# Softmax exponentials read straight from PSUM with a bias, one step earlier

## The diff under test

The subtraction of the maximum from the 128x256 scores into `sh` is removed. VectorE instead computes a 128x4 `bias`, minus the maximum times the inverse norm, in the same place of its list. The exponentials read the scores in PSUM with that bias, the same scale and the same sum. On ScalarE they move from unit n-1 in step n, ahead of `ln_square`, to unit n in step n, behind it. The scores of unit n+1 on TensorE now wait for the exponentials of unit n where they waited for its subtraction.

```diff
--- before.py
+++ after.py
@@ -178,7 +178,7 @@
         rn = sb("rn", [P, R4, 8])
         rn_lo = sb("rn_lo", [P, R4, 4], BF16)
         peak = sb("peak", [P, R2, 4])
-        sh = sb("sh", [P, R3, COLS])
+        bias = sb("bias", [P, R2, 4])
         pe_ = sb("pe", [P, R3, COLS])
         total = sb("total", [P, R3, 4])
         rtotal = sb("rtotal", [P, R2, 4])
@@ -257,7 +257,7 @@
         swapped = q_k("swapped"); cosined = q_k("cosined"); sined = q_k("sined"); rotsum = q_k("rotsum")
         sumsq = sem("sumsq"); floored = sem("floored"); lognorm = sem("lognorm"); rnorm = sem("rnorm")
         rn_parts = sem("rn_parts"); spread_norm = sem("spread_norm"); keys_ready = sem("keys_ready")
-        scored = sem("scored"); peaks = sem("peaks"); shifted = sem("shifted"); exps = sem("exps")
+        scored = sem("scored"); peaks = sem("peaks"); biased = sem("biased"); exps = sem("exps")
         recips = sem("recips"); normed = sem("normed"); probs = sem("probs"); turned = sem("turned")
         v_proj = sem("v_proj"); v_raw = sem("v_raw"); v_parts = sem("v_parts")
         v_moved = [sem(f"v_moved_{i}") for i in range(V_RING)]
@@ -573,7 +573,7 @@
                 pe.wait_ge(rotsum[0], n + 1)
                 if n:
 
-                    pe.wait_ge(shifted, n)
+                    pe.wait_ge(exps, n)
                 if n < FILLED:
                     keep_clock(B_S, 2)
                 for h in range(2):
@@ -800,16 +800,15 @@
 
             def exponents(n):
 
-                act.wait_ge(shifted, n + 1)
-                act.wait_ge(rnorm, n + 1)
+                act.wait_ge(biased, n + 1)
                 if n >= R3:
                     act.wait_ge(normed, n - R3 + 1)
                 for h in range(2):
                     for j in range(2):
                         i = 2 * h + j
                         cols = slice(i * 2 * WIN, (i + 1) * 2 * WIN)
-                        last = act.activation(pe_[:, n % R3, cols], sh[:, n % R3, cols], ACT.Exp,
-                                              scale=rn[:, n % R4, 2 * j + h:2 * j + h + 1], accum_out=total[:, n % R3, i:i + 1])
+                        last = act.activation(pe_[:, n % R3, cols], PS[:, B_S + h, j * 2 * WIN:(j + 1) * 2 * WIN], ACT.Exp,
+                                              bias=bias[:, n % R2, i:i + 1], scale=rn[:, n % R4, 2 * j + h:2 * j + h + 1], accum_out=total[:, n % R3, i:i + 1])
                 last.then_inc(exps, 1)
 
             def copy_values(n):
@@ -888,8 +887,8 @@
                 chunk(step, 3, ln_rstd)
                 chunk(step, 5, next_tokens)
                 unit(step, -3, keep_heads, 1)
-                unit(step, -1, exponents)
                 chunk(step, 2, ln_square)
+                unit(step, 0, exponents)
                 unit(step, 1, copy_values)
                 next_rotary(step, 4)
                 unit(step, -2, keep_heads, 0)
@@ -1049,12 +1048,14 @@
                 dve.wait_ge(scored, n + 1)
                 dve.tensor_reduce(peaks_of(n), raw, AX_X, ALU.max).then_inc(peaks, 1)
 
-            def shift(n):
+            def bias_of_peaks(n):
                 dve.wait_ge(peaks, n + 1)
-                if n >= R3:
-                    dve.wait_ge(exps, n - R3 + 1)
-                dve.tensor_tensor(sh[:, n % R3, :].rearrange("p (h j k) -> p h j k", h=2, j=2), raw,
-                                  peaks_of(n).unsqueeze(3).to_broadcast([P, 2, 2, 2 * WIN]), ALU.subtract).then_inc(shifted, 1)
+                dve.wait_ge(rnorm, n + 1)
+                if n >= R2:
+                    dve.wait_ge(exps, n - R2 + 1)
+                dve.scalar_tensor_tensor(out=bias[:, n % R2, :].rearrange("p (h j) -> p h j", h=2), in0=peaks_of(n), scalar=-1.0,
+                                         in1=rn[:, n % R4, 0:4].rearrange("p (j h) -> p h j", h=2),
+                                         op0=ALU.mult, op1=ALU.mult).then_inc(biased, 1)
 
             def invert_sums(n):
                 dve.wait_ge(exps, n + 1)
@@ -1126,7 +1127,7 @@
                 chunk(step, 3, ln_scale)
                 unit(step, -1, invert_sums)
                 chunk(step, 3, ln_shift)
-                unit(step, 0, shift)
+                unit(step, 0, bias_of_peaks)
                 unit(step, -1, divide)
                 chunk(step, 4, next_x)
                 unit(step, 3, swap, 1)
```

## What the kernel has to compute

```python
x = layernorm(x + sparse_attention(x))          # 16 heads of 8, only once
y = x
for i in range(6):
    h = shift_tokens(y)
    q, k, v = split(h @ Wqkv[i], 3)             # 16 heads of 64
    q = l2norm(q) * q_scale[i];  k = l2norm(k) * k_scale[i]
    q = rotary(q);  k = rotary_inverse_scale(k)
    sim = q @ k.T * 8.0                         # windows of 32 queries, 64 keys
    attn = softmax(where(mask, -inf, sim))
    y = y + (attn @ v) @ Wo[i]
    y = y + (a * gelu(gate)) @ W2[i] + b2[i]    # a, gate from layernorm(shift_tokens(y)) @ W1[i] + b1[i]
x = layernorm(x + y)
```

## Where the time went without the edit

| what | value |
|---|---|
| time, median of 3 (lowest to highest) | 497.96 us (491.41 to 498.12) |
| span of the profiled core (slowest of 8) | 490.1 us (others 478.2 to 487.1) |
| TensorE matmul busy | 441.3 us, 90% |
| VectorE busy | 398.7 us, 81% |
| ScalarE busy | 386.1 us, 79% |
| GpSimd busy | 280.9 us, 57% |

### One profiled run, no edit

The page is one execution under the profiler, slowest core; times in us unless marked ns, Lnnn a source line. Parts: engine busy times, 40 slices in busy tenths (PEclk is TensorE's granted clock), DMA queues, the critical chain, the costliest instruction groups (busy, mean ns, idle before and its releaser), DMA issues.

```text
span 490.1 us, 23304 instructions; the slowest of 8 cores (478.2 to 490.1 us)
## 1 busy us (share of the span) xinstructions
PE 441.3 (90%) x8768; PEld 348.7 (71%) x8782; DVE 398.7 (81%) x1424; ACT 386.1 (79%) x1562; POOL 280.9 (57%) x430
## 2 busy tenths in 40 slices
PE   9898889999999989999989889898898989898884
PEld 4566566777878767877777767677776868777663
DVE  2664799899899966697999899998999698999622
ACT  3576368798889956877898898989899698988844
POOL 0500579666587754475876587775877565666100
PEclk9665688888888875595999999999999699999777
DMA  7700022140112230121130222311212310001000
GB/s 167 226 2 1 1 68 74 57 129 28 55 57 58 60 106 20 28 62 52 56 130 28 58 67 58 113 58 42 75 56 61 107 30 25 24 25 31 21 1 16
DMA packets 22863, 28.60 MB, mean 58 GB/s; under 512 B 4192, under 2 KB 20960, under 8 KB 22752
## 3 DMA queue, kind: packets, MB, share of 16 engines
q1 hardware_dynamic: 22752, 27.10, 19.1%
HBM read 18.24 MB, written 0.20 MB: 38 GB/s over the span
## 4 chain that ended last, share of the span: by engine, by line
PE 61%; ACT 17%; DVE 11%; issue 9%; DMA 1%; SPq 1%; DVEq 0%; POOL 0%; ACTq 0%
PE PS L616 12%; PE PS L634 9%; PE PS L521 7%; PE PS L534 6%; ACT L863 5%; PE PS L564 4%; ACT heads L836 3%; PE PS L658 3%; PE PS L587 3%; PE PS L665 3%; PE PS L549 2%; PE PS L390 2%; DVE rt L1015 2%; ACT sq L786 2%; ACT pe L811 2%
## 5 line engine op out<-in xcount | busy, mean ns | idle before, releaser
L1174 POOL TENSOR_TENSOR rsum<-rt 128x256 f32<-128x256 f32 (+1 forms) x144 | 100.4, 717 | 70.0 <-DVE rt L1015 36.6
L1162 POOL TENSOR_TENSOR sq_lo<-sq 128x256 bf16<-128x256 f32 (+1 forms) x144 | 91.1, 641 | 57.1 <-ACT sq L786 56.0
L811 ACT ACTIVATE pe<-sh,rn 128x64 f32<-128x64 f32 x288 | 96.7, 337 | 1.8
L836 ACT ACTIVATE heads<-PS 64x128 f32<-64x128 f32 (+1 forms) x288 | 75.3, 261 | 17.6 <-PE PS L616 13.5
L616 PE MATMUL PS<-pT,v_before 32*128 32x64 bf16 x1584 | 77.8, 197 | 4.7 <-ACT heads L836 4.2
L616 PEld LDWEIGHTS PS<-pT,v_before 32*128 32x128 bf16 x1584 | 59.3, 96 | 27.1 <-issue 15.2
L616 PE MATMUL PS<-pT,v_own 32*128 32x64 bf16 x1584 | 76.9, 195 | 0.0
L786 ACT ACTIVATE sq<-PS 128x256 f32<-128x256 f32 (+1 forms) x144 | 52.8, 368 | 26.3 <-PE PS L521 24.2
L521 PE MATMUL PS<-xs,w_qkv 128*128 128x128 bf16 (+1 forms) x864 | 73.1, 228 | 0.3
L616 PEld LDWEIGHTS PS<-pT,v_own 32*128 32x128 bf16 x1584 | 62.1, 98 | 0.0
L1004 DVE STREAM_SHUFFLE partner<-PS 128x256 f32<-128x256 f32 (+1 forms) x144 | 60.8, 422 | 0.0
(11 more groups left out here) (116 smaller groups left out, 972.9 us busy)
## 6 DMA issues: line engine op xcount, KB each, us to landing
w_qkv<-in_w_qkv SPq DMA_DIRECT2D x48, 192.0 KB, 2.8
v_before<-v_own SPq DMA_DIRECT2D x72, 96.0 KB, 2.0
wo<-in_wo SPq DMA_DIRECT2D x6, 512.0 KB, 4.6
w<-in_w SPq DMA_DIRECT2D x6, 384.0 KB, 5.0
v_before<-v_own SPq DMA_DIRECT2D x48, 32.0 KB, 1.9
w<-in_w SPq DMA_DIRECT2D x6, 192.0 KB, 5.2
rot<-in_rot SPq DMA_DIRECT2D x1, 768.0 KB, 6.5
wq_a_sb<-in_wq_a SPq DMA_DIRECT2D x1, 256.0 KB, 3.1
```

What stands on the lines that cost most here:

```text
L811: last = act.activation(pe_[:, n % R3, cols], sh[:, n % R3, cols], ACT.Exp, scale=rn[:, n % R4, 2 * j + h:2 * j + h + 1], accum_out=total[ ...
L836: last = act.activation(dst[:, g:], src[:, g:], ACT.Copy)
L1162: pool.tensor_tensor(pairs_of(sq_lo[:, n % R3, c, :])[:, :, u:], pairs_of(words)[:, :, u:], pairs_of(part(words, HIGH))[:, :, u:], ALU.sub ...
L1174: pool.tensor_tensor(pairs_of(rsum[:, n % R4, c, :])[:, :, u:], turned_by(0), turned_by(1), ALU.add).then_inc(rotsum[c], 1)
```

## Forecast, written ahead of the run

VectorE and ScalarE were taken to share the limit at 5.6 us a step; a ring through both makes it 7.6, and 2.0 us over 71 steps is 142, taken as 138: 498 + 138 = 636 us, range 600 to 665.

## On the chip

Slower: a run takes 47.1% more time than it did.

The change makes the kernel 1.471 times as slow (95% interval 1.4589 to 1.4831): 728.13 us (727.94 to 731.27, 4 runs) against 497.52 us. The prediction, 636 us with a range of 600 to 665, had the direction and the ring through ScalarE and VectorE, and missed the size by 92 us.

The account below looks back on a forecast made before the run.

Parts of the forecast that it names:

- the ring through ScalarE and VectorE: VectorE's bias, then ScalarE's exponentials, copy and squares, then VectorE's swap up to the next bias: 7.6 us a step, not 5.6.
- the place of the exponentials: On ScalarE, exponentials n wait for the same step's bias, with copy, heads and squares of n+3 behind them: 138 us more.
- The ring through VectorE: ScalarE 1.46 and 1.23 us, VectorE 4.18 plus 0.15, two hand-overs 0.1: 7.1 us before extra work.
- LayerNorm work: VectorE's hid row of 0.75 us and its like, every fourth step inside the ring: about 0.35 us added.
- rotary scaling: Extra work on ScalarE inside the ring: 0.15 us added.
- the 4 us that the prediction took off for overlaps: In the first steps of each layer's masked windows a few 2.0 us losses overlap: 142 us taken as 138.
- TensorE, which must restart after the copy, fits inside that ring: TensorE's restart after ScalarE's copy of the values was claimed to fit inside the 7.6 us ring, with no time added.
- the exponentials' own price: ScalarE's exponentials were left at their old price, since the bytes they read do not grow.
- The saving on VectorE: A 0.41 us subtraction goes, a product of 0.15 us comes: 0.26 us in 72 steps, 19 us saved.
- The other side: VectorE's queue so late that squares arrive before it asks, ring never binds: 479 us; faster by over 2% given 0.04.

## Review

### Why the prediction was right in direction and 92 us short

**The main cause of the 231 us is the place of the exponentials, as predicted.** The exponentials of unit n moved into the step that makes their bias, ahead of ScalarE's copy of the values and of the squares of unit n+3, which TensorE and VectorE need before they can get on to the next bias. With nothing but that move, subtraction and SBUF operands kept, the kernel takes 745.2 us against 491.9 of the kernel before; the changed kernel takes 728.1. So the move by itself is enough for the whole loss. A step grew from 5.60 to 8.92 us, and in the changed kernel ScalarE waits 215 us for the bias, VectorE 161 us for the squares and TensorE 106 us for the copy.

**The ring through VectorE was sized well.** Without extra work it was put at 7.1 us, and LayerNorm work (0.35) and rotary scaling (0.15) were added as means over all steps, 7.6 in all. Two steps of the changed kernel ran at full clock and show it undisturbed. From the bias that starts at 424.15 to the one at 431.82 are 7.67 us, with one rotary scaling of 0.51 us on ScalarE in the way and no LayerNorm work; from 639.19 to 646.12, with neither, 6.93 us. So the 7.1 was right within 0.2 us. What LayerNorm work adds, and the 4 us that the prediction took off for overlaps, no run shows. VectorE's rows in the first of them (the last column is its wait):

```profile
424.15 0.13 DVE L1056 SCALAR_TENSOR_TENSOR bias<-peak,rn 128x4 f32<-128x4 f32 x1
...
427.55 0.01 DVE L1003 LOAD_MASK_SELECT partner<-PS  x1 [2.09 <-ACT sq L786]
...
431.66 0.15 DVE L1026 TENSOR_SCALAR sumsq_sb<-PS 128x8 f32<-128x8 f32 x1
...
431.82 0.20 DVE L1056 SCALAR_TENSOR_TENSOR bias<-peak,rn 128x4 f32<-128x4 f32 x1
```

No wait for TensorE's sums stands before the row of 431.66. The windows of four steps, from bias to bias (length, then busy us of PE, PEld, DVE, ACT, POOL, then clock, DMA share, GB/s):

```profile
397.86:406.77 8.91, 8.07 (x110) 6.49 (x108) 4.79 (x20) 4.15 (x18) 4.20 (x6) 0.57 0.12 36
406.77:414.67 7.90, 6.05 (x98) 4.23 (x95) 5.06 (x21) 4.11 (x19) 4.17 (x6) 0.64 0.07 22
424.15:431.82 7.67, 5.68 (x120) 4.71 (x118) 5.17 (x20) 4.67 (x20) 3.87 (x6) 1.00 0.02 5
639.19:646.12 6.93, 5.33 (x118) 4.48 (x116) 4.83 (x20) 4.16 (x19) 2.97 (x6) 1.00 0.05 14
```

**The step that failed: "TensorE, which must restart after the copy, fits inside that ring".** In the two steps of full clock it does; both are light in feed-forward matmuls, and whether it would in the others was not run. But those two are the exception. TensorE, which in the kernel before was busy for 91% of the time from 150 to 440 us, now stands idle for about 1.5 us in each step, and its granted clock fell from 0.85-0.93 to 0.59-0.63 as a mean of each core. The same six matmuls of a projection take 0.51 us in the step of clock 1.00 and 0.80 in the one at 409:

```profile
409.02 0.80 PE L521 MATMUL PS<-xs,w_qkv 128*128 128x128 bf16 x6 [1.81 <-ACT v_own L819]
...
426.41 0.51 PE L521 MATMUL PS<-xs,w_qkv 128*128 128x128 bf16 x6 [1.34 <-ACT v_own L819]
```

Then the way through TensorE becomes the longer one, and VectorE waits a second time, for the sums of squares and for other products of TensorE. Its waits in the changed kernel between 200 and 600 us (us in total, times, longest):

```profile
DVE sumsq_sb L1026 <- PE PS L551: 32.2, 38, 1.5
DVE keys L1039 <- PE PS L564: 26.3, 35, 1.6
```

With the three smaller ones for feed-forward and output products (9.6, 6.5 and 5.7 us) these are 80 us in 45 steps, 1.8 us a step; in the kernel before, the same five make 0.5 us a step (27.4 us between 150 and 440 us). The prediction had put this term at nothing. A step became 8.92 us and not 7.6, and 71 times that difference is 94 us, the size of the miss; that the waits grew by about as much, 1.3 us a step, fits, though some of them overlap with the wait for the squares.

What the lower clock costs stood already in the trace of the kernel before. After a gap of 2.29 us on TensorE, ending at 178.20 us, its clock fell for some steps. One of them, with TensorE busy throughout, took 8.24 us; one with nearly the same matmuls at full clock took 5.06:

```profile
181.80:190.04 8.24, 8.24 (x128) 6.73 (x127) 4.75 (x19) 3.93 (x19) 2.73 (x5) 0.50 0.05 15
322.00:327.06 5.06, 4.93 (x126) 4.05 (x126) 4.62 (x20) 3.83 (x18) 3.82 (x7) 1.00 0.15 43
```

That both parts, the wait for the copy and the clock, are real was tried. With the copy of the values put ahead of the exponentials, so that TensorE need not wait for them there, the changed kernel takes 667.0 us instead of 728.1. With each key projection issued three times, 768 matmuls without use that fill part of the idle stretch, it takes 690.9 us, at a clock of 0.72 to 0.75: more work for TensorE, 37 us less. How the 92 us of the miss divide between clock and order within TensorE's list was not separated further. The Trainium skill, TensorE: Matmul & The Clock Gate, Part 1, tells of a gate before the array that passes only some of the clock's pulses depending on how busy TensorE has been lately. The traces agree in direction: with 105.9 us of waiting for the copy the mean clock is 0.59 to 0.63, with 72.0 us in the kernel of the tripled key projection 0.72 to 0.75.

**A small omitted term: the exponentials' own price.** The prediction set it to nothing, since the bytes do not grow. Measured are 403 ns each from PSUM with bias and scale against 337 from SBUF with the scale alone. Since neighbours overlap, the ring feels less than four times that difference: from the first exponential to the copy are 1.55 us where the prediction had 1.46. That is 0.1 us a step, some 7 us in all, and not the reason of the miss.

```profile
398.03 0.41 ACT L810 ACTIVATE pe<-PS,bias,rn 128x64 f32<-128x64 f32 x1 [4.86 <-DVE bias L1056]
...
399.58 0.39 ACT L819 ACTIVATE v_own<-PS 128x256 f32<-128x256 f32 x1
```

Which of bias and source makes it was not run. The Trainium skill, ScalarE: Activation LUTs, What ACT_TABLE_LOAD costs, has about 93 ns for each pointer operand of an activation; a rise of 66 ns, with a source change beside it, agrees in sign and order of size. The saving on VectorE, a bias of 0.13 us for a subtraction of 0.41, came as expected, and is already in the ring of 7.1 us.

**A second cause lies behind the first, and the prediction passed it by.** The exponentials read the banks that the next scores are written to, so the scores have to wait for them instead of for VectorE's subtraction. In the kernel before, that wait alone, one line, makes 788.3 us; the fusion with the exponentials left in their old place makes 802.1, so leaving out the move would not have saved the change. In the changed kernel this wait hides behind the first ring: TensorE has already stood still for the copy, which comes after the exponentials. The profile shows no wait of the scores for them there, and with the move alone, without that wait, the kernel is no faster (745.2 us). So the move, although it does the harm that was measured, is the milder choice once the fusion is made: 728 against 802 us. Even with the exponentials behind copy, heads, squares and norms the fused kernel takes 663 us. The Trainium skill, PSUM — Partial Sum Buffer, PSUM bank collisions raise a hardware error, states that two engines may not use one bank and the same 32 partitions at once, not even at different columns; by that rule the other columns of the same banks would not do as a second buffer. No run here tries it.

**The other side did not come near.** It was that the squares would arrive before VectorE asks for them, 479 us. VectorE waited 161 us for them.

### What to carry to other kernels

An intermediate copy can be a decoupling buffer, which lets one engine go on before another is done: the subtraction into SBUF cost 0.41 us a step, and let TensorE reuse the scores' banks an entire exponential pass earlier. Before fusing it away, ask who then holds the banks, and for how long, in the order of the engine that reads them. When an operation moves into the step that makes its operand, write out each ring (who waits for what stands behind it in the in-order list) through every engine, and price TensorE's part also at half clock: here a new idle stretch of about 1.5 us in each step came with a mean clock of 0.6 instead of 0.9.

### What the runs showed of the hardware that was not expected

- A kernel in which TensorE counts as 82% busy sat at a granted clock of 0.59 to 0.63 as a mean over its whole length, and 768 added matmuls raised that to 0.72-0.75 and saved 37 us.
- In the kernel before, after a gap of 2.29 us, TensorE ran a step at a granted clock of 0.50 with no idle time in it: 8.24 us, against 5.06 for nearly the same matmuls at full clock.
- An exponential on 128x64 takes 403 ns with a bias from SBUF and its input in PSUM, 337 ns with its input in SBUF and no bias.
- One changed wait of TensorE, on ScalarE's exponentials instead of VectorE's subtraction, moved a 494 us kernel to 788 us: 157 us of waiting that the profile shows at that line; the rest goes with a lower clock (0.58 to 0.60) and further waits, which were not separated.
